# Expert blocks after nine attention groups instead of eight, with their waits taken bank by bank

## The diff under test

The expert blocks follow group 8 instead of group 7, so group 8 runs in the early form and seven groups remain in the late form. The four waits of TensorE ahead of the blocks become one wait there and three inside the first two blocks. The packing of batches 2 and 3 is cut into finer steps, so that divisions and the projection's sum come between them; the pieces of batch 3, and the slots in which VectorE adds expert rows, are placed anew. The projections of batches 2 and 3 use bank 7 instead of 6. In the last group TensorE masks tiles 2 to 4 (before, all five; VectorE cuts tiles 0 and 1), and its value products are issued one or two slots earlier.

```diff
             (6, 3): ("tr", 2, 1), (6, 4): ("tr", 2, 2), (7, 0): ("tr", 2, 3), (7, 2): ("tr", 2, 4), (7, 3): ("tr", 2, 5),
-            (8, 1): ("tr", 3, 0), (8, 4): ("tr", 3, 1), (9, 2): ("tr", 3, 2), (10, 0): ("tr", 3, 3),
+            (8, 2): ("tr", 3, 0), (8, 3): ("tr", 3, 1), (9, 1): ("tr", 3, 2), (9, 4): ("tr", 3, 3),
             (10, 3): ("tr", 3, 4), (11, 1): ("tr", 3, 5),
...
         PACK = {(0, 4): (1, 0), (1, 0): (1, 1), (1, 1): (1, 2), (1, 2): (1, 3),
-                (4, 0): (2, 0), (4, 4): (2, 1), (5, 0): (2, 2), (5, 1): (2, 3),
-                (6, 2): (3, 0), (6, 4): (3, 1), (7, 0): (3, 2), (7, 4): (3, 3)}
-        BLOCKS_AFTER = 2 * G1
+                (4, 0): (2, "roots"), (4, 3): (2, "scale"), (4, 4): (2, 1), (5, 0): (2, 2), (5, 2): (2, 3),
+                (6, 2): (3, "roots"), (6, 3): (3, "scale"), (6, 4): (3, 1), (7, 0): (3, 2), (7, 3): (3, 3)}
+        BLOCKS_AFTER = 2 * G1 + 1
...
-        def masked_by_pe(gi):
-            return gi < BLOCKS_AFTER or gi == GROUPS - 1
+        def masked_by_pe(n):
+            return n < BLOCKS_AFTER * NT or n >= (GROUPS - 1) * NT + 2
+        def ao_bank(b):
+            return 7 if b >= 2 else 6
...
-        ADD_EXPERTS = {(11, 2): (0, 0), (11, 4): (0, 1), (12, 1): (1, 0), (12, 4): (1, 1),
-                       (14, 0): (2, 0), (14, 4): (2, 1), (15, 2): (3, 0), (15, 3): (3, 1)}
+        ADD_EXPERTS = {(10, 0): (0, 0), (11, 0): (0, 1), (12, 0): (1, 0), (13, 0): (1, 1),
+                       (14, 0): (2, 0), (15, 0): (2, 1), (15, 3): (3, 0), (15, 4): (3, 1)}
...
                 sc.wait_ge(wo_ps, b)
-            nc.scalar.activation(aoT, bank(6), ACT.Copy).then_inc(aoT_out, 1)
+            nc.scalar.activation(aoT, bank(ao_bank(b)), ACT.Copy).then_inc(aoT_out, 1)
...
                     pe.wait_ge(s["aT"], t)
+                if (l, t) == (1, 0):
+                    pe.wait_ge(o_out, BLOCKS_AFTER)
                 for a in range(2):
...
                 pe.wait_ge(s["yb"], t + 1)
+                if (l, t) == (1, 0):
+                    pe.wait_ge(ao_set, BLOCKS_AFTER - 1)
+                if (l, t) == (1, 1):
+                    pe.wait_ge(piece_out, piece_no("tr", 3, 1))
                 down0 = (GU, 0)[l]
...
                                             qT[rows, b % 2, h // 2, kc * P:N], start=(col == 0),
-                                            stop=not masked_by_pe(gi) and (hh, kc, bk, col) in TILES[t][-2:])
-                if masked_by_pe(gi):
+                                            stop=not masked_by_pe(n) and (hh, kc, bk, col) in TILES[t][-2:])
+                if masked_by_pe(n):
                     for hh, kc, bk, col in TILES[t]:
...
                     pe.wait_ge(o_out, gi - 1)
-                if masked_by_pe(gi):
+                if masked_by_pe(gi * NT + t2):
                     pe.wait_ge(p_set, gi * NT + t2 + 1)
...
                 pe.wait_ge(o_out, gi + 1)
-                if gi % G1 == 0 and gi >= G1:
+                if gi % G1 == 0 and gi >= G1 and ao_bank(gi // G1 - 1) == 6:
                     pe.wait_ge(wo_out, gi // G1)
...
                 pe.wait_ge(ao_set, (b + 1) * G1)
+                if ao_bank(b) == 7:
+                    pe.wait_ge(piece_out, len(PIECES))
+                    if b == B - 1:
+                        pe.wait_ge(wo_out, B - 1)
                 for i in range(CPB):
-                    last = nc.tensor.transpose(bank(6)[:, i * P:(i + 1) * P], ao[:, i, :], ident)
+                    last = nc.tensor.transpose(bank(ao_bank(b))[:, i * P:(i + 1) * P], ao[:, i, :], ident)
                 last.then_inc(aoT_ps, 1)
...
                 for i in range(CPB):
-                    last = nc.tensor.matmul(bank(6)[:, i * D:(i + 1) * D], aoT[:, i * P:(i + 1) * P], wo[:],
+                    last = nc.tensor.matmul(bank(ao_bank(b))[:, i * D:(i + 1) * D], aoT[:, i * P:(i + 1) * P], wo[:],
                                             start=True, stop=True)
...
                     pv_step(gi - 1, 4)
+                if t == 2 and last:
+                    pv_step(gi, 0)
+                if t == 3 and last:
+                    pv_step(gi, 1)
+                if t == 3 and not last:
+                    pv_step(gi, 0)
                 if t == 3:
-                    pv_step(gi, 0)
                     o_transposes(gi - 1)
-                if t == 4:
+                if t == 4 and not last:
                     pv_step(gi, 1)
...
                     pe.wait_ge(p_set, BLOCKS_AFTER * NT)
-                    pe.wait_ge(o_out, BLOCKS_AFTER)
-                    pe.wait_ge(ao_set, BLOCKS_AFTER - 1)
-                    pe.wait_ge(piece_out, piece_no("tr", BLOCKS_AFTER // G1, 5))
                     block_matmuls(pe, 1)
...
-            def pack_norm(b):
+            def pack_roots(b):
...
                     beat("rooted")
+            def pack_scale(b):
                 link(V.tensor_tensor(nt[:, 0:nn], nv[:, 0:nn], ny[:, 0:nn], ALU.mult))
...
                                      ny[:, 0:nn].rearrange("p (h o) -> p h o", o=1).broadcast_to([P, nn, HD]), ALU.mult))
+            def pack_norm(b):
+                pack_roots(b)
+                pack_scale(b)
...
             pack_steps = (pack_norm, pack_rotate, pack_split, pack_lay)
+            pack_parts = {"roots": pack_roots, "scale": pack_scale}
...
                 xb4 = x[:, b * CPB:(b + 1) * CPB, :]
-                return V.tensor_tensor(xb4, xb4, bank(6).rearrange("p (c d) -> p c d", c=CPB), ALU.add)
+                return V.tensor_tensor(xb4, xb4, bank(ao_bank(b)).rearrange("p (c d) -> p c d", c=CPB), ALU.add)
...
                     block_vectors(v, 1)
-                if (gi, 0) == (BLOCKS_AFTER + 2, 0):
+                if gi == 10:
                     expert_weights()
                 for t in range(NT):
-                    if not masked_by_pe(gi) and t != 2:
+                    if not masked_by_pe(gi * NT + t) and t != 2:
                         cut_diagonals(gi, t)
...
                         wo_add(b - 1).then_inc(wo_out, 1)
-                    if not masked_by_pe(gi) and t == 2:
+                    if not masked_by_pe(gi * NT + t) and t == 2:
                         cut_diagonals(gi, t)
...
                         q, step = PACK[gi, t]
-                        pack_steps[step](q)
+                        (pack_parts[step] if step in pack_parts else pack_steps[step])(q)
                     if (gi, t) == (2, 4):
```

## The program it belongs to

```python
xn = _layernorm(x)
x = x + attn(xn, w_qkv, w_o) + ffn(xn, Wg, W1, W2, W3)

# attn: 16 query heads of width 8, 4 key/value groups, 512 positions
q, k, v = split(xn @ w_qkv)
q, k = rope(l2norm(q)), rope(l2norm(k))
scores = where(causal, q @ k.T / sqrt(8), -1e30)
out = (softmax(scores) @ v) @ w_o

# ffn: 8 experts, each token goes to the 2 of the highest gate value
top_v, top_i = top_k(xn @ Wg.T, 2)
for e in range(8):
    h1, h2 = xn @ W1[e].T, xn @ W2[e].T
    out += (h1 * sigmoid(h1) * h2 @ W3[e].T) * w_e
```

## Baseline

| what | value |
| --- | --- |
| time, median of 3 runs | 499.47 us (496.55 to 501.05) |
| profiled execution: its time, its span | 501.36 us, 499.5 us |
| TensorE busy (PE) | 433.6 us, 87% of the span |
| VectorE busy (DVE) | 346.2 us, 69% |
| ScalarE busy (ACT) | 232.0 us, 46% |
| GpSimd busy (POOL) | 144.5 us, 29% |
| chain that ended last | PE 59%, DVE 29%, ACT 6%, issue 3%, DMA 2% |

### Its profile

One profiled execution on the slowest core, in us unless ns is written; L12 is line 12 of the kernel. 1 busy time (PEld: TensorE's weight loads), 2 busy tenths in 40 slices (PEclk: granted clock), 3 DMA queues, 4 the chain that ended last, 5 costly groups with the idle time before them and its releaser, 6 DMA issues.

```text
span 499.5 us, 9732 instructions
## 1 busy us (share of the span) xinstructions
PE 433.6 (87%) x3286; PEld 296.5 (59%) x3286; DVE 346.2 (69%) x992; ACT 232.0 (46%) x375; POOL 144.5 (29%) x135
## 2 busy tenths in 40 slices
PE   0897999999997998986789698986969999979895
PEld 0776769669674765866734345442537888734343
DVE  5941575789732665788699979749496777747973
ACT  2352350430524553251000764764685666588782
POOL 1200000005714000588286000077720000047760
PEclk9998999999998999999789898988998999999998
DMA  8990000000100221001600000011111223211220
GB/s 257 358 378 8 1 0 1 2 1 30 51 28 21 76 79 49 22 22 28 261 9 0 1 2 0 2 49 49 54 52 49 85 85 85 64 42 52 75 82 25
DMA packets 37672, 31.65 MB, mean 63 GB/s; under 512 B 4224, under 2 KB 35328, under 8 KB 37376
## 3 DMA queue, kind: packets, MB, share of 16 engines
q1 hardware_dynamic: 31616, 22.20, 14.0%
q0 software_dynamic: 3072, 6.30, 4.4%
q10 hardware_dynamic: 2944, 2.59, 1.7%
HBM read 18.75 MB, written 12.32 MB: 62 GB/s over the span
## 4 chain that ended last, share of the span: by engine, by line
PE 59%; DVE 29%; ACT 6%; issue 3%; DMA 2%; ACTq 0%; DVEq 0%
PE ps L864 8%; PE ps L512 6%; PE ps L495 6%; PE ps L1133 5%; PE ps L489 4%; PE ps L997 3%; PE ps L1110 3%; PE ps L1040 3%; PE ps L504 3%; DMA arenaA<-in_wfc 2%; PE ps L1048 2%; PE ps L482 2%; DVE arenaA L1516 2%; ACT arenaA L841 2%; PE ps L1008 2%
## 5 line engine op out<-in xcount | busy, mean ns | idle before, releaser
L841 ACT ACTIVATE arenaA<-ps 128x1024 f32<-128x1024 f32 x60 | 59.9, 1032 | 22.2 <-PE ps L1115 20.3
L667 POOL DMA_INDIRECT xs<-sorted_y,slot x32 | 32.0, 1001 | 127.2 <-DMA sorted_y<-yb 118.5
L755 ACT ACTIVATE arenaA<-ps 128x1024 f32<-128x1024 f32 x32 | 32.8, 1025 | 69.0 <-PE ps L864 69.0
L661 POOL DMA_INDIRECT sorted_x<-xn,slot x32 | 32.0, 1001 | 64.2 <-DVE slot L1405 54.7
L560 DVE TENSOR_TENSOR act<-sg,ps 128x256 f32<-128x256 f32 x62 | 26.1, 421 | 34.7 <-ACT sg L432 33.8
L512 PEld LDWEIGHTS ps<-experts,aT 128*128 128x128 f32 x248 | 35.1, 192 | 20.7 <-issue 19.6
L661 POOL DMA_INDIRECT sorted_x<-xs,slot x16 | 15.8, 985 | 104.3 <-DVE xs L1522 99.7
L512 PE MATMUL ps<-experts,aT 128*128 x248 | 39.2, 281 | 2.5 <-ACT aT L436 2.5
L1133 PE MATMUL ps<-arenaA,arenaC 128*32 128x256 f32 (+2 forms) x480 | 40.9, 402 | 0.4 <-DVE arenaA L1655 0.4
L864 PE MATMUL ps<-high,low 128*128 128x512 f32 x144 | 39.2, 411 | 0.0
L1110 PE MATMUL ps<-arenaA 64*128 64x512 bf16 (+3 forms) x256 | 32.2, 312 | 6.0 <-ACT arenaA L841 3.4
(11 more groups left out here) (208 smaller groups left out, 915.1 us busy)
## 6 DMA issues: line engine op xcount, KB each, us to landing
experts<-in_experts SPq DMA_DIRECT2D x2, 3072.0 KB, 15.1
xb<-sorted_x SPq DMA_DIRECT2D x62, 64.0 KB, 1.8
sorted_y<-yb SPq DMA_DIRECT2D x62, 64.0 KB, 1.6
sorted_x<-zero SPq DMA_DIRECT2D x1, 2496.0 KB, 24.5
sorted_x<-zero SPq DMA_DIRECT2D x1, 1472.0 KB, 17.6
x<-in_x SPq DMA_DIRECT2D x4, 256.0 KB, 6.2
out_x<-x SPq DMA_DIRECT2D x4, 256.0 KB
const<-in_const ACTq DMA_DIRECT2D x1, 640.0 KB, 11.4
```

The source lines that it names most:

```text
L661: pool.indirect_dma_start(out=xs_dr[l][:, :], out_offset=bass.IndirectOffsetOnAxis(slot[l + k][:, c:c + 1], 0), in_=src(c), in_offset=None ...
L667: pool.indirect_dma_start(out=dst(c), out_offset=None, in_=y_dr[l][:, :], in_offset=bass.IndirectOffsetOnAxis(slot[l + k][:, c:c + 1], 0)) ...
L755: nc.scalar.activation(dst, pair_banks(n), fn).then_inc(unit_out, 1)
L841: nc.scalar.activation(p_tile(n).rearrange("p (a n) -> p a n", a=2), pair_banks(n), ACT.Exp, scale=float(1.0 / np.sqrt(np.float32(HD)))).t ...
```

## A guess before measuring

VectorE's packing, then the 39 expert blocks, last GpSimd's 32 gathers were taken to set the time. Gathers' end 485.1 + landing 2 + sums 2.3 + tail 7.0 + later blocks 3.8 = 500.2 us; predicted 500.3, range 495.5 to 505 us.

## On the chip

New time over old: 1.0051, so slower.

The changed kernel is slower by half a per cent: a median of 500.79 us (498.29 to 505.75, 22 runs) against 498.22 us for the kernel before in 22 runs beside it; ratio 1.0051, 95% interval 1.0033 to 1.0070.

The account below looks back on a forecast made before the run.

Parts of the forecast that it names:

- fewer groups behind them to no effect: Behind the blocks: seven groups instead of eight, about 6 us less, which does not reach the end.
- The sum: End of the kernel: 485.1 + 2 + 2.3 + 7.0 + 3.8 = 500.2 us.
- The blocks' start: First expert block product: moves by 8.2 - 2.4 - 2.0 = +3.8 us, and blocks and gathers with it.
- a group of 8.2 us: Ahead of the blocks: group 8 moved there, estimated at 8.2 us with mask products and two layout pieces.
- the sum ahead of the layout: Packing of batch 2: with the projection's sum first, TensorE goes on about 2.4 us earlier.
- the finer waits: Last value product to first block product: waits taken bank by bank, 1.8 us instead of 3.8, 2.0 saved.
- The gathers as the floor under the end: Behind the blocks: GpSimd's 32 gathers take as long as before, ending at 485.1 us before the +3.8 us shift.
- VectorE's stall for batch 0: Slot (10, 0): VectorE's sum waits some 6 us for eight gathers, most of it hidden under the gathers' floor.
- Landing 2 us: After the last gather ends: an estimated 2 us to land before batch 3's sums.
- two sums 2.3 us: Near the end, after the last gather lands: batch 3's two sums on VectorE take 2.3 us.
- last division to the end 7.0 us: Kernel's end: 7.0 us from the last division to the span's end, taken from the kernel before.
- The strongest way to the other side: Slower case: group 8 needs 10 us among the layout pieces and the (10, 0) stall is not made up, about 505 us.

## Looking back

### Why the prediction was right, and where it was off

The main cause: the changed kernel waits for GpSimd's 32 gathers of expert rows. They can only start when the last expert block is stored, and the ninth group ahead of the blocks put the blocks' start off by 3.66 us. With half the gathers left out, the changed kernel fell from 500.79 to 493.69 us, while the kernel before stayed where it was (498.28 against 498.47 us). With the blocks put back behind eight groups, the slots of the last transposes and of the expert sums with them, and the rest of the change kept, it took 495.87 us, 2.6 us less than the kernel before. Where the wait shows depends on the slots of the sums: as changed, VectorE stands 5.08 us in the middle and 2.00 us at the end; with the sums of the first batches in later slots it stood 3.65 us in the middle and not at the end, and the time was the same, 500.29 us. Moving a group from behind the blocks to ahead of them saves work in a stretch that the gathers fill anyway, and pays for it in a stretch that everything waits for.

The prediction was 500.3 us, a little slower than before, within 1%; measured were 500.79 us and +0.5%. The mechanism came as forecast: the blocks later, fewer groups behind them to no effect, the gathers as the floor. The sum was too short, by the gathers' own time above all: as a change the forecast was 0.8 us on the 499.47 us from which it started, and 2.6 us were measured.

- **The blocks' start, forecast +3.8 us: +3.66 us.** It was to be put off by a group of 8.2 us, less the gain from the sum ahead of the layout (2.4 us; measured 2.3), less that from the finer waits (2.0 us). Counted in both traces from a common mark, the first exponential of group 4, the last value product ahead of the blocks (group 8's instead of group 7's) ended 6.2 us later than before (forecast 5.8); from there to the first block product 1.3 us pass instead of 3.8. The agreement holds to about 1.5 us, as TensorE's granted clock behind the mark was 0.57 in the profile of the kernel before and 1.00 in that of the changed one; in two further profiles of the same code up to the blocks, with a low clock there too, the delay was 5.04 us. And the saving ahead of the blocks does not come from the waits alone: with the blocks behind eight groups and the same waits, 3.8 us still passed there, since VectorE's packing of the last batch then ended last, and the start moved by 0.84 us only. In the changed kernel that packing ended 6.3 us ahead of the first block product, while TensorE worked on group 8. The move itself cost 4.5 us by the profile of the changed kernel, and 5.9 us by the two with a low clock.
- **The gathers as the floor under the end: right, but sized too short.** The step said that the gathers take as long as before, 43.0 us; they took 45.5. This is the largest term that was off. The prediction also said that most of VectorE's stall for batch 0 hides under the same floor. The stall was 5.08 us long. With the sums of the first three batches put late the kernel took 499.51 us beside 502.67 us for the change on the same chip, 0.4% less by the ratios; so some 2 us of the stall show and 3 hide, roughly, as the two intervals overlap. In the traces 1.1 us of the 2 are shorter gathers, and 0.5 to 0.9 us a shorter wait for their landing.
- **Landing 2 us, two sums 2.3 us, last division to the end 7.0 us.** From the last gather's end on GpSimd to batch 3's sum 2.45 us passed, the two sums took 2.34 us, the end 7.9 us. The prediction carried the end over from the kernel before. There, the last four transposes and the eight matmuls of the last projection took 0.67 and 1.65 us; here 1.04 and 2.09 us, at a granted clock that had fallen to a mean of 0.57 (492 to 496 us), after TensorE had stood 2.80 us for the last sums.
- **The sum.** From the rows of the kernel before, the forecast end was 500.2 us on that trace's time, 0.7 us behind its span's end, and it was then given as a device time, though that execution's device time was 501.36 us; shifted by the 3.55 us by which that mark lies apart in the two traces, the changed kernel ended at 503.25. The missing 3 us are the gathers (+2.5), the landing (+0.45) and the end (+0.9), less 0.7 us in the stretch of the blocks (granted clock 0.97 before, 1.00 after). That 500.3 came so near to the median of 500.79 us is partly luck: the rise was forecast at 0.8 us and measured at 2.6, but the kernel before is 498.22 us over 22 runs, 1.25 us below the figure from which the prediction started, and that hid most of the difference.
- **The strongest way to the other side**, a group 8 of 10 us and a stall not made up (505 us), did not come: the blocks' start moved by 3.7 to 5 us, and of the stall of 5.08 us some 3 were made up.

### What to carry to other kernels

Before work is moved from behind a stage to ahead of it, ask what else starts when the stage ends: a serial chain of transfers there (here 32 gathers at 1.3 to 1.4 us each) is a floor that the moved work did not lengthen but did cover, and the move delays it by all that it puts ahead. Leaving out half of such a chain in both kernels, before and after, tells in one pair of runs which of them it bounds. A consumer that is placed in an in-order queue ahead of its data's arrival stops everything behind it, so its slot is worked out from the arrival, not from the share of work done. Two profiles that are compared from a common mark can still differ by where the clock fell: read the granted clock of each stretch first (here 1.5 us in one slot).

### What the runs showed of the hardware

**A gather took 0.95 to 1.5 us on GpSimd in the two kernels.** In the changed kernel 21 took 1.12 us or less and 11 took 1.34 to 1.50 us; before, 4 were that long. Each is followed by 0.30 us until the next. In GpSimd's timeline of the changed kernel, one gather while VectorE stood still and two in its busiest stretch:

```profile
449.14 0.96 POOL L677 DMA_INDIRECT arenaA<-sorted_y,slot  x1 [0.30 <-issue]
...
464.57 1.39 POOL L677 DMA_INDIRECT xs<-sorted_y,slot  x1 [0.31 <-issue]
466.27 1.41 POOL L677 DMA_INDIRECT xs<-sorted_y,slot  x1 [0.30 <-issue]
```

VectorE's instructions that read two tiles of SBUF (diagonals and expert sums) covered 69% of the time of the 11 long gathers, and 38% of that of the 21 short ones; in the kernel before, 81% for the 4 long ones and 55% for the others. The Trainium skill, "GPSIMD Engine Reference", section "Key points", says that GpSimd shares its SBUF interfaces with VectorE and contends with instructions that have two SBUF inputs. The overlap in these traces fits it, and so do the gathers where the sums came last and VectorE had no long stall in the middle to catch up from: 44.4 us in all against 45.5. No run took VectorE's instructions away alone, so the cause of the long gathers is argued, not shown.

**The clock after a wait.** Stretches of 10 us of the changed kernel, core 0 (stretch, length, busy time and instructions of PE, PEld, DVE, ACT, POOL, then TensorE's granted clock, DMA share, GB/s):

```profile
440.00:450.00 10.00, 8.48 (x96) 3.94 (x96) 5.42 (x13) 9.82 (x12) 6.64 (x7) 1.00 0.19 47
450.00:460.00 10.00, 5.43 (x42) 2.55 (x44) 4.87 (x13) 2.72 (x4) 7.87 (x8) 0.66 0.18 47
460.00:470.00 10.00, 10.00 (x124) 3.81 (x124) 9.40 (x24) 9.12 (x11) 7.87 (x8) 1.00 0.26 67
...
490.00:500.00 10.00, 3.10 (x12) 2.41 (x12) 2.99 (x10) 0.60 (x1) 0.00 (x0) 0.63 0.09 26
```

TensorE waits for VectorE behind the stall, and at the end for the last sums; in both stretches the granted clock is a mean of 0.66 and 0.63, a mixture of its two levels, 1.2 and 2.4 GHz, where it is 1.00 in the busy stretches around. The last projection's eight matmuls took 2.09 us in the changed kernel, and 1.17 us with half the gathers left out, where TensorE's waits ahead of them were 0.75 us at most. So a wait may be paid for twice, but that is argued, not shown: with waits as short, the same matmuls took 1.65 us in the kernel before, and 2.05 us with the sums of the first batches in later slots.
